# DLRM tower on one core: the last tile's four product segments issued in one row, ahead of the preceding tile's layers, and a stationary operand of 123 instead of 128 columns for all products

### Which function is being tuned?

```python
e = jnp.stack([tbl_0[ids[:, 0]], ..., tbl_25[ids[:, 25]]], axis=1)
combined = jnp.concatenate((dense_features[:, None, :], e), axis=1)     # 2048 x 27 x 128
interactions = jnp.einsum('bfd,bgd->bfg', combined, combined)
z = jnp.concatenate((dense_features, interactions[:, iu, ju]), axis=1)
h = jnp.concatenate([z, r_dense_features], axis=1)
h = jnp.maximum(h @ W_top1 + b_top1, 0.0)                                # 607 -> 512
h = jnp.maximum(h @ W_top2 + b_top2, 0.0)                                # 512 -> 256
y = h @ W_top3                                                           # 256 -> 1
```

### Which lines change?

It has three parts.

1. **The products' stationary operand** is `feats[:, at:at + OWN]`, with OWN = 3 x 32 + 27 = 123 columns: the last sample's five columns of zeros are left out. The result has 123 partitions. The copies read 27 partitions of each block instead of 32, and since nothing writes the other five partitions of `diag` any more, VectorE clears both `diag` buffers once, behind `one_hot(8)`; ScalarE waits for that before its loop (`diag_ready`).
2. **The last tile.** Segment 3 of tile 15 comes directly behind segment 2, and `first_layer(14)` and `second_layer(14)` stand behind them. The tail's dense part and `turn_pairs(15)` go between `first_layer(14)` and `second_layer(14)`. `third_layer(14)` goes between the pair part of the last first layer and the last second layer.
3. **The finishing of tile 14.** Its first layer is finished on ScalarE (four activations) instead of VectorE, and VectorE makes the table of tile 15 before it finishes the second layer of tile 14. `copy_result(14)` stands behind the last tile's two activations.

```diff
+LAST = TILES - 1
+OWN = (GS - 1) * W + SLOTS
...
                     last = nc.scalar.activation(
-                        diag[t % 2][W * i:W * (i + 1), s * SEG_GROUPS * SLOTS:(s + 1) * SEG_GROUPS * SLOTS],
+                        diag[t % 2][W * i:W * i + SLOTS, s * SEG_GROUPS * SLOTS:(s + 1) * SEG_GROUPS * SLOTS],
                         prod_part(prod[s % 2], i), ACT.Copy)
...
-            for t in range(TILES):
+            act.wait_ge(diag_ready, 2)
+            for t in range(LAST):
...
-            copy_result(TILES - 2)
-            copy_pairs(TILES - 1, look)
+            read_products(LAST, 0)
+            copy_result(LAST - 2)
+            read_products(LAST, 1)
+            copy_pairs(LAST - 1)
+            read_products(LAST, 2)
+            read_products(LAST, 3)
+            act.wait_ge(l1_full, LAST)
+            for n in range(N1):
+                last = nc.scalar.activation(h1[:, n * P:(n + 1) * P], mlp[:, n * P:(n + 1) * P], ACT.Relu,
+                                            bias=b1_sb[:, n:n + 1])
+            last.then_inc(h1_ready, 1)
+            copy_pairs(LAST, look)
             for n in range(0, N1, 2):
                 act.wait_ge(tail_l1_full, n + 1)
                 nc.scalar.activation(h1[:, n * P:(n + 1) * P], tail_bank(n), ACT.Relu, bias=b1_sb[:, n:n + 1])\
                     .then_inc(tail_h1_ready[0], 1)
+            copy_result(LAST - 1)
             act.wait_ge(tail_l2_full, 1)
...
             one_hot(NS)
+            for i in range(2):
+                nc.vector.memset(diag[i][:, :], 0.0).then_inc(diag_ready, 1)
             dve.wait_ge(w_dense_in, 32)
...
-                    if s == 2 and t >= 1:
+                    if s == 2 and 1 <= t < LAST:
                         finish_first_layer(t - 1)
-                    if s == 3 and t >= 1:
+                    if s == 3 and 1 <= t < LAST:
                         finish_second_layer(t - 1)
-            make_table(TILES - 1)
+            make_table(LAST)
+            finish_second_layer(LAST - 1)
...
-                    own = feats[:, at:at + P]
+                    own = feats[:, at:at + OWN]
+                    group = feats[:, at:at + P]
                     to = (g // BANK_GROUPS) * BANK + (g % BANK_GROUPS) * GS * SLOTS
-                    last = nc.tensor.matmul(prod[s % 2][:, to:to + GS * SLOTS], own,
-                                            own.rearrange("d (s w) -> d s w", w=W)[:, :, 0:SLOTS],
+                    last = nc.tensor.matmul(prod[s % 2][0:OWN, to:to + GS * SLOTS], own,
+                                            group.rearrange("d (s w) -> d s w", w=W)[:, :, 0:SLOTS],
                                             start=True, stop=True)
...
-            for t in range(TILES):
+            for t in range(LAST):
...
-            third_layer(TILES - 2)
-            last_dense = dense[(TILES - 1) % DENSE]
-            pe.wait_ge(dense_in[(TILES - 1) % DENSE], 16 * TILES // DENSE)
+            products(LAST, 0)
+            third_layer(LAST - 2)
+            products(LAST, 1)
+            turn_pairs(LAST - 1)
+            products(LAST, 2)
+            products(LAST, 3)
+            first_layer(LAST - 1)
+            last_dense = dense[LAST % DENSE]
+            pe.wait_ge(dense_in[LAST % DENSE], 16 * TILES // DENSE)
             pe.wait_ge(prod_read, SEGS * TILES)
             for n in range(N1):
                 nc.tensor.matmul(tail_bank(n), w1_sb[:, PC * H1 + n * P:PC * H1 + (n + 1) * P], last_dense[:, :],
                                  start=True, stop=False)
-            turn_pairs(TILES - 1, look)
+            turn_pairs(LAST, look)
+            second_layer(LAST - 1)
             pe.wait_ge(pairs_t_ready, TILES)
...
                 last.then_inc(tail_l1_full, 1)
+            third_layer(LAST - 1)
             for n in range(N2):
...
-            pe.wait_ge(y_ready, TILES - 1)
+            pe.wait_ge(y_ready, LAST)
```

More of the change, by code:

```diff
@@ L133, in tower_program @@
         one_made = sem("one_made")
+        diag_ready = sem("diag_ready")
         row_no_ready = sem("row_no_ready")
@@ L345, in _ @@
                 .then_inc(tail_h2_ready[0], 1)
-            copy_result(TILES - 1)
+            copy_result(LAST)
         @block.vector
@@ L565, in prod_part @@
 def prod_part(buf, i):
-    return buf[W * i:W * (i + 1), :].rearrange("p (k r) -> p k r", k=SEG_BANKS)[:, :, 0:BANK_GROUPS * GS * SLOTS]\
+    return buf[W * i:W * i + SLOTS, :].rearrange("p (k r) -> p k r", k=SEG_BANKS)[:, :, 0:BANK_GROUPS * GS * SLOTS]\
         .rearrange("p k (g r) -> p k g r", g=BANK_GROUPS)[:, :, :, i * SLOTS:(i + 1) * SLOTS]
```

### What does the profiler show before the change?

The page is one execution under the profiler, slowest core; times in us unless marked ns, Lnnn a source line. Parts: engine busy times, 40 slices in busy tenths (PEclk is TensorE's granted clock), DMA queues, the critical chain, the costliest instruction groups (busy, mean ns, idle before and its releaser), DMA issues.

```text
span 409.9 us, 8420 instructions
## 1 busy us (share of the span) xinstructions
PE 380.7 (93%) x3248; PEld 371.3 (91%) x3248; DVE 244.0 (60%) x684; ACT 221.1 (54%) x461; POOL 275.5 (67%) x296
## 2 busy tenths in 40 slices
PE   0396699999999999999999999999999999999996
PEld 0395699999999999999999999999999999999885
DVE  4599868375593847467484737657395747621422
ACT  2256276557375546647365546647464555637531
POOL 4777777777777777777777777777777777760000
PEclk9979999999999999999999999999999999999999
DMA  7986833323322333333332333333333332220000
GB/s 164 274 223 136 215 86 87 80 74 91 72 77 69 88 79 80 83 73 83 85 77 69 83 82 74 91 73 80 72 79 81 85 77 62 57 53 1 2 0 2
DMA packets 25732, 35.02 MB, mean 85 GB/s; under 512 B 8710, under 2 KB 19478, under 8 KB 25693
## 3 DMA queue, kind: packets, MB, share of 16 engines
q0 software_dynamic: 9216, 18.89, 19.3%
q1 hardware_dynamic: 14396, 15.45, 15.7%
q10 hardware_dynamic: 2080, 0.15, 0.4%
HBM read 34.45 MB, written 0.01 MB: 84 GB/s over the span
## 4 chain that ended last, share of the span: by engine, by line
PE 86%; DVE 5%; ACT 3%; DMA 2%; issue 1%; SPq 1%
PE look L442 28%; PE prod L469 27%; PE mlp L487 10%; PE turn L453 7%; PE mlp L498 6%; PE mlp L489 3%; DMA dense<-in_dense_rows 2%; DVE onehot L356 2%; PE mlp L506 2%; DVE table_lo L404 1%; ACT feats L280 1%; PE mlp L479 1%; ACT diag L295 1%; PE prod L548 1%; ACT table_hi L268 1%
## 5 line engine op out<-in xcount | busy, mean ns | idle before, releaser
L260 POOL DMA_INDIRECT rows<-in_tbl,ids x288 | 274.7, 954 | 91.3 <-issue 84.8
L356 DVE TENSOR_SCALAR onehot<-wanted,row_no 125x256 fp32r<-125x256 int32 x528 | 164.0, 381 | 18.8 <-PE look L442 18.3
L295 ACT ACTIVATE diag<-prod 32x216 f32<-32x216 f32 x256 | 87.6, 342 | 144.4 <-PE prod L469 142.2
L442 PE MATMUL look<-onehot,table_hi 125*128 125x256 f32 x528 | 137.4, 297 | 23.0 <-DVE table_lo L404 18.3
L442 PE MATMUL look<-onehot,table_lo 125*128 125x256 f32 x528 | 131.9, 287 | 0.0
L469 PE MATMUL prod<-feats 128*128 128x108 f32 x1024 | 124.1, 274 | 1.8 <-ACT feats L280 1.1
L442 PEld LDWEIGHTS look<-onehot,table_hi 125*128 125x128 f32 x528 | 103.1, 195 | 24.6 <-issue 24.6
L469 PEld LDWEIGHTS prod<-feats 128*128 128x128 f32 x1024 | 119.5, 192 | 2.6 <-ACT feats L280 1.4
L442 PEld LDWEIGHTS look<-onehot,table_lo 125*128 125x128 f32 x528 | 103.4, 196 | 0.0
L379 DVE TENSOR_SCALAR h<-mlp,b_sb 128x128 f32<-128x128 f32 x90 | 26.0, 344 | 128.2 <-PE mlp L489 83.4
L280 ACT ACTIVATE feats<-turn 128x512 f32<-128x512 f32 (+1 forms) x80 | 78.4, 1021 | 1.4 <-PE turn L453 0.2
(11 more groups left out here) (39 smaller groups left out, 89.6 us busy)
## 6 DMA issues: line engine op xcount, KB each, us to landing
wanted<-in_small_ids SPq DMA_DIRECT2D x64, 128.0 KB, 3.4
rows<-in_tbl,ids POOLq DMA_INDIRECT x288
feats<-in_tbl SPq DMA_DIRECT2D x7, 448.0 KB
dense<-in_dense_rows SPq DMA_DIRECT2D x16, 64.0 KB, 3.3
w_sb<-in_w_pairs SPq DMA_DIRECT2D x1, 702.0 KB
feats<-in_tbl SPq DMA_DIRECT2D x1, 560.0 KB
w_sb<-in_w SPq DMA_DIRECT2D x1, 512.0 KB
feats<-in_tbl SPq DMA_DIRECT2D x7, 52.0 KB
```

The costliest lines, as they stand in the source:

```text
L260: gp.indirect_dma_start(rows[:, q % SLOTS_OF_ROWS, f * D:(f + 1) * D], None, large_tables[g + f], bass.IndirectOffsetOnAxis(ap=ids[:, t, g ...
L295: last = nc.scalar.activation(diag[t % 2][W * i:W * (i + 1), s * SEG_GROUPS * SLOTS:(s + 1) * SEG_GROUPS * SLOTS], prod_part(prod[s % 2], ...
L356: made = nc.vector.tensor_scalar(onehot[v % 2][:, c - row_nos_at(h), :], wanted[v % WANTED][0:CP, :], row_no[:, c:c + 1], None, ALU.is_equal)
L442: last = nc.tensor.matmul(look[:, 0:BS], part_of(part, k)[:, c * D:(c + 1) * D], onehot[v % 2][:, c, :], start=(c == 0 and part is table_h ...
```

### What were the times without the change?

| | before |
|---|---|
| median of 3 runs | 412.22 us (411.3 to 412.38) |
| the profiled execution, device time | 411.75 us |
| its span, first to last instruction | 409.9 us |
| TensorE busy | 380.7 us, 93% of the span |
| TensorE weight loads busy | 371.3 us |
| VectorE, ScalarE, GpSimd busy | 244.0, 221.1, 275.5 us |
| mean granted TensorE clock | 0.992 |

### What did the forecast say?

TensorE's own instructions were taken to bound the kernel, with the load setting the product interval. Columns 3.97 us plus tail 2.45 us gave 6.4 us less, forecast as 405.6 us, range 404.2 to 407.7.

### Did it help?

The kernel now needs 1.3% less time.

| | before | changed |
|---|---|---|
| median | 412.0 us (4 runs, 411.3 to 412.38) | 406.69 us (4 runs, 405.37 to 407.43) |
| profiled execution, device time | 411.75 us | 406.45 us |
| its span | 409.9 us | 404.6 us |

The ratio is 0.9869 with a 95% interval of 0.984 to 0.9899: 5.3 us, or 1.3%, faster. The forecast was 6.4 us, and 405.6 with a range of 404.2 to 407.7.

The account below looks back on a forecast made before the run.

Parts of the forecast that it names:

- The load bounds the product interval: Product segments: loads, 0.112 us apart, set the pace; five columns fewer save 4.2 ns per load, 3.97 us in all.
- Rounding up: Rival on product loads: 123 columns rounded up to a multiple of 8, 16 or 32, leaving 2.45 us; chance 0.05.
- a lost short way: Rival on product loads: under 128 columns they leave a fast path, 41 ns more each, 39 us slower; chance 0.02.
- The clearing is hidden: Head: two diag memsets on VectorE, 1.6 us, delay neither one_hot(9)'s lookup nor ScalarE's first copy; cost nothing.
- The tail: After segment 2 of tile 15: earlier table and pair part, less the inserted third layer, save 2.45 us; bounds 2.0 to 3.1.
- four are 1.5 us: Tail, ScalarE: the four activations finishing tile 14's first layer take 1.5 us, from 395.99 to 397.50.
- TensorE's wait for them: Tail, before second_layer(14): TensorE waits some 0.35 us for ScalarE's four activations.
- The inserted third layer: Tail: third_layer(14), hidden in a wait before, is now on the path and costs 0.7 us; bounds 0.43 and 0.8.
- The gathers do not hold: GpSimd's gathers, 22.6 us a tile, stay ahead of TensorE's 23.3; rival that they bind, 407 to 409 us, chance 0.03.
- The rivals that make it faster: Whole kernel: columns do not count (0.05), the tail gives nothing (0.05), gathers become the bound (0.03); all still faster.
- the slower one: Rival on product loads: under 128 columns they leave a short way, 449 us with the tail's gain; chance 0.02.
- the last line: Whole kernel, closing chances against a measurable 1.2 us: faster 0.95, same 0.02, slower 0.03.

Follow-up runs that it names:

- experiment 2: The kernel before with 123 columns, the clearing of diag and its wait, and the old tail: median 407.51 us, ratio 0.9893.
- experiment 11: The changed kernel with four more 128x864 memsets on VectorE ahead of the two that clear diag: 407.25 us, one run.
- experiment 1: The changed kernel with the products' stationary operand back at 128 columns, copies of 32 partitions and no clearing, so the new tail alone: median 409.49 us, ratio 0.9924.
- experiment 4: The changed kernel with the third layer of tile 14 moved behind the last second layer: median 404.95 us, ratio 0.9817.
- experiment 6: The changed kernel with only segment 3's new place in the tail; VectorE finishes both of tile 14's layers before the last table: median 412.05 us, ratio 0.9962.
- experiment 9: The changed kernel with segment 3 of tile 15 back behind first_layer(14), the new ScalarE/VectorE sharing kept: median 409.61 us, ratio 0.9929.
- experiment 3: The changed kernel with extra unused f32 identity matmuls in TensorE's waits before the first product: median 404.75 us, ratio 0.9811.
- experiment 5: The changed kernel with both extra matmuls in the head's waits and tile 14's third layer behind the last second layer: median 404.26 us, ratio 0.9785.
- experiment 12: The kernel of experiment 5 with the third layer's stationary operand widened from one column to 96: median 400.61 us, ratio 0.9698.

### Why was the prediction right, and where it was off?

- **The load bounds the product interval, 4.2 ns for five columns: right.** 0.107 for 0.112 us; 4.00 us alone (experiment 2) for 3.97 forecast; and the line held at 120 and 108 columns. At 64 the interval inside a segment is 0.092, so there something else sets it; that it is the matmul's 108 columns is argued, as no run changed them. The mean load of 187 ns lies in the 187 to 188 forecast.
- **Rounding up, and a lost short way: both fall.** 128, 123, 120, 108 and 64 columns took 192, 187, 185, 175 and 137 ns. By the rule of the Trainium skill that the forecast weighed (TensorE: Matmul & The Clock Gate, section "Weight-path perf modes — Fast Weight Load (FWL) and DoubleRow"), a load of 123 loses only what a load of 128 had, and FP32 has nothing; for the products the trace agrees. The turned rows load their 128 columns at type f32 in 145 ns, 142 to 146 in the other runs, against the letter of that rule; why is open.
- **The clearing is hidden: right.** 1.6 us on VectorE, no wait behind it; experiment 11 found the edge with 4.0 us more.
- **The tail: mechanism right, one term mis-sized.** 2.78 us (experiment 1) for 2.45. The step was "four are 1.5 us": the four activations took 1.14. I had taken their rate from copies that follow each other without overlap (four in 1.40 us), and one activation's 369 ns as its share; in a row they start (1.14 - 0.37)/3 = 0.26 us apart. So they were 0.36 us too dear. TensorE's wait for them, forecast at 0.35 us, was 0.1 (the second layer starts 0.22 us behind the start of the last transpose, for 0.11), and in experiment 1 the pair part starts 15.13 us behind segment 0 of tile 15, 3.36 earlier than before, for 3.05: nearly the whole miss. The inserted third layer cost 0.7 as priced, and experiment 4 got 0.54 back.
- **Both halves of the tail are needed.** The forecast costed them in one timeline, which was right, but said nothing of each alone. Experiments 6 and 9 show +1.3 and -0.3 us (the latter with its clock's share taken out), for -2.8 together.
- **The gathers do not hold: right** for this change; at 108 columns they begin to.
- **The head: what the forecast lacked.** It took the head of the profiled execution as fixed. Behind the first product the change gave 6.8 us, more than the 6.4 forecast; the median fell by 5.3. In the profiled execution the first product comes 1.5 us later, and 1.4 of it is the lower clock on the last lookup of the head. Experiment 1 has the same stretch without clearing or cut, and with the matmuls of experiments 3, 5 and 12 the longest executions are gone. In the session of experiment 4 the two parts together are worth some 7 us in the median (7.6 less 0.54). That the four runs of the changed kernel had, in the middle, a worse head than those of before is argued from this; only one head of each was seen. So it is in part luck that the median fell inside the range: a gain larger than forecast behind the first product, against a head that the forecast had not costed.
- **The range and the chances.** It takes the columns at 4.1 and 3.0 us; no row gives these two, and the bounds worked out were 5.2 and nothing. The rivals that make it faster, with the forecast, add up to 0.96 and the slower one is 0.02, where the last line has 0.95 and 0.03.

### What carries over to other kernels?

When matmuls stream fewer columns than they load, the load sets their interval, and each column of padding in the stationary operand has its price (0.84 ns here, over a thousand loads); but don't let the stationary operand shrink to 64 columns or fewer between wider ones without measuring: here, at 64 columns and at one, the switch cost more than the columns saved, and padding a tiny operand up paid. In a tail, a reordering pays only when the engine that starts the last chain is free at the moment its input comes: cost the moves together, and for each moved block ask what it had covered. Before a stage that is bound by another engine hands over to one bound by TensorE, see at which clock TensorE will arrive.

### What was not expected of the hardware?

- Between stationary operands of 64 columns or one and wider ones, matmul starts are 0.20 us apart at the entry and 0.19 to 0.20 at the exit, for 0.11; with 96, 108, 120, 123 and 128 columns there is nothing of it. Widths between 64 and 96 weren't tried.
- Activations of 128x128 with bias and maximum on ScalarE, 368 ns each, start 0.26 us apart in a row; copies of 27x216, 342 ns each, start 0.35 apart (1.40 us for four).
- The lower clock costs where TensorE itself is the bound: 1.4 us on one lookup of 20 instructions, 1.55 us on 24 of the tail. Extra matmuls in TensorE's waits, 49 of 128x128 with results that nobody reads, gave 0.7 us in the median of experiment 5 against 4, and a spread of 0.9 us for 3.4.
